# Weighting expert results when they leave PSUM, and summing four of six of them on TensorE, in a one-core decoder layer

**Profile.** How to read it: one execution, slowest core, us unless ns; L and a number is a source line. 1 busy time by engine, 2 the same in 40 slices (tenths; PEclk the granted TensorE clock), 3 DMA queues, 4 the chain that set the end, 5 groups by cost and what they waited for, 6 DMA issues and landing times.

```text
span 1100.6 us, 33853 instructions
## 1 busy us (share of the span) xinstructions
PE 912.5 (83%) x9048; PEld 786.3 (71%) x9048; DVE 804.5 (73%) x2626; ACT 414.6 (38%) x1061; POOL 553.4 (50%) x748
## 2 busy tenths in 40 slices
PE   6899999999789999999976999999999999960000
PEld 5788788877579888889864788888888888850000
DVE  6787778777467887887866767667766766637998
ACT  3555555555254444444421222222322323221112
POOL 1122222222237778777772466565555655663545
PEclk9999999999899999999996999999999999995555
DMA  9455665565113333333443677777777777628996
GB/s 300 130 180 172 187 183 163 167 189 177 53 51 110 120 114 114 119 113 109 145 160 111 181 218 227 227 230 222 217 226 230 219 230 226 193 81 281 290 300 202
DMA packets 145409, 197.17 MB, mean 179 GB/s; under 512 B 19421, under 2 KB 120278, under 8 KB 145368
## 3 DMA queue, kind: packets, MB, share of 16 engines
q1 hardware_dynamic: 79592, 106.17, 32.3%
q0 software_dynamic: 20032, 51.55, 12.7%
q10 hardware_dynamic: 45744, 38.96, 12.3%
HBM read 105.76 MB, written 95.03 MB: 182 GB/s over the span
## 4 chain that ended last, share of the span: by engine, by line
PE 63%; DVE 11%; issue 8%; DMA 7%; POOL 4%; ACT 3%; ACTq 2%; DVEq 2%; POOLq 0%; SPq 0%
PE psum L831 8%; PE psum L808 7%; PE psum L581 6%; PE psum L812 4%; DMA arena<-expert_rows 4%; PE psum L825 4%; PE psum L762 4%; PE psum L841 4%; PE psum L640 3%; PE psum L570 3%; PE psum L594 3%; DMA arena<-expert_results 2%; PE psum L605 2%; PE psum L773 2%; PE psum L619 2%
## 5 line engine op out<-in xcount | busy, mean ns | idle before, releaser
L1136 POOL DMA_INDIRECT expert_results<-arena,udest x224 | 229.4, 1024 | 174.4 <-issue 144.8
L1118 POOL DMA_INDIRECT expert_rows<-row,dest x192 | 188.1, 980 | 55.3 <-issue 46.8
L1092 POOL TENSOR_TENSOR xnb<-xn,c_bout 128x256 f32<-128x256 f32 x32 | 23.4, 730 | 212.3 <-DVE ln_r L1219 202.5
L831 PE MATMUL psum<-uxt,arena 128*128 128x128 f32 x896 | 114.9, 281 | 0.0
L831 PEld LDWEIGHTS psum<-uxt,arena 128*128 128x128 f32 x896 | 104.2, 191 | 9.7 <-issue 9.7
L808 PE MATMUL psum<-arena 128*128 128x256 f32 x448 | 106.0, 380 | 1.3 <-issue 1.3
L1580 DVE COPY arena<-arena 128x512 f32 x224 | 86.0, 445 | 28.8 <-issue 26.9
L1564 DVE COPY arena<-arena 128x384 f32 x224 | 78.4, 374 | 36.9 <-issue 23.7
L1031 ACT ACTIVATE arena<-psum 128x512 f32<-128x512 f32 x56 | 33.5, 598 | 187.7 <-PE psum L812 147.0
L762 PE MATMUL psum<-x2t,c_sgu 128*128 128x128 f32 x768 | 98.4, 278 | 0.0
L762 PEld LDWEIGHTS psum<-x2t,c_sgu 128*128 128x128 f32 x768 | 93.7, 193 | 2.1 <-issue 0.4
(11 more groups left out here) (208 smaller groups left out, 1980.4 us busy)
## 6 DMA issues: line engine op xcount, KB each, us to landing
expert_rows<-zeros SPq DMA_DIRECT2D x64, 536.0 KB, 4.9
arena<-expert_rows ACTq DMA_DIRECT2D x224, 134.0 KB
arena<-expert_results SPq DMA_DIRECT2D x32, 768.0 KB, 6.0
arena<-in_w_experts SPq DMA_DIRECT2D x64, 256.0 KB
arena<-in_w_experts SPq DMA_DIRECT2D x64, 192.0 KB
xn<-in_x SPq DMA_DIRECT2D x32, 128.0 KB, 2.1
cbt<-in_ctx_t SPq DMA_DIRECT2D x32, 128.0 KB, 4.8
arena<-in_ctx SPq DMA_DIRECT2D x32, 128.0 KB, 2.1
```

The source lines that it names most:

```text
L831: m = pe.matmul(ps_hm[:, v * P:(v + 1) * P], uw[:, 4 * u + v, c * (IM + IQ):c * (IM + IQ) + IM], uxt[:, 8 * u + 2 * v + c, :], start=c == ...
L1118: pool.indirect_dma_start(listd, bass.IndirectOffsetOnAxis(ap=dest[u][:, j:j + 1], axis=0), row[u][:], None).then_inc(sem(f"scatter{u}"), 16)
L1136: pool.indirect_dma_start(yd, bass.IndirectOffsetOnAxis(ap=udest[u][:, v:v + 1], axis=0), uy[:, 4 * u + v, :], None, bounds_check=T * K - ...
```

**Timings so far.**

| | us |
|---|---|
| median of three runs | 1104.82 |
| lowest, highest | 1101.13, 1104.85 |
| span of the profiled execution | 1100.6 |
| the profiled execution's own time | not given; the median less the span is 4.2 |
| TensorE busy | 912.5 (83%) |
| VectorE busy | 804.5 (73%) |
| GpSimd busy | 553.4 (50%) |
| ScalarE busy | 414.6 (38%) |

**Computes.**

```python
probs = softmax(x @ gate_w.T)                   # 64 experts
topk_w, topk_idx = top_k(probs, 6)
topk_w = topk_w / sum(topk_w)
combine = sum(one_hot(topk_idx, 64) * topk_w[..., None], axis=1)
h = silu(einsum('th,eih->tei', x, experts_w1))
y = einsum('tei,ehi->teh', h, experts_w2)
routed_out = einsum('teh,te->th', y, combine)   # six results a token, weighted
out = routed_out + shared_out                    # then layernorm(x + out)
```

**Patch.** Four edits that belong together:

- The row grows from 268 to 274 floats. `w_exp` writes the six exponentials into the row, not into `weights`; they go with it to the expert list. `scatter` gets a wait for `wexp_done`. `weights` and its multiplication (L1529) go.
- VectorE's `place_mul` and `place_sum` pick the place and the exponential together (24 to 48 elements a row), and `place_int` makes a second, small copy, `uweight`.
- `y_evac` becomes four instructions of 128x256 with a per-row scale, and waits for `uweight`.
- In the last stage TensorE adds four of the six results in PSUM by multiplying with the identity; VectorE adds the fifth and sixth, and then multiplies by 1/`wsum` and adds `xall` in one instruction. Five VectorE instructions a tile in place of eight.

```diff
-ROW = D + 2 * K
+ROW = D + 3 * K
+ON_PE = 4
-        uplace = sb("uplace", [P, 4, K])
-        uplace_s = [sb(f"uplace_s{u}", [P, 4]) for u in range(2)]
+        uplace = sb("uplace", [P, 4, 2, K])
+        uplace_s = [sb(f"uplace_s{u}", [P, 4, 2]) for u in range(2)]
+        uweight = [sb(f"uweight{u}", [P, 4]) for u in range(2)]
+        ps_sum = [psum[:, i, 0:D] for i in range(4)]
 # TensorE, after quads(...)
+            def sum_results(k, u):
+                t = 4 * k + u
+                pe.wait_ge(*ld("y6_ld", k, u))
+                pe.wait_ge(*ev("e_first", t - 4))
+                for j in range(ON_PE):
+                    m = pe.matmul(ps_sum[u], ident[:], y6[u][:, j, :], start=j == 0, stop=j == ON_PE - 1)
+                m.then_inc(sem("es_ready"), 1)
+            tiles(pe, [(0, sum_results)], ways=4)
 # ScalarE
-                act.activation(slot(weights, t), top[u][:, 0:K], ACT.Exp, bias=ntop[u][:],
+                act.activation(row[u][:, D + 2 * K:ROW], top[u % 2][:, 0:K], ACT.Exp, bias=ntop[u % 2][:],
                                accum_out=wsum[:, bass.ds(t, 1)]).then_inc(sem("wexp_done"), 1)
 # y_evac
-                act.activation(uy[:, 4 * u:4 * u + 2, :], ps_uy[:, 0:2, :], ACT.Copy)
-                act.activation(uy[:, 4 * u + 2:4 * u + 4, :], ps_uy[:, 2:4, :], ACT.Copy).then_inc(sem("y_evac"), 1)
+                act.wait_ge(*ev("uweight_done", 2 * k + u))
+                for v in range(4):
+                    m = act.activation(uy[:, 4 * u + v, :], ps_uy[:, v, :], ACT.Identity, scale=uweight[u][:, v:v + 1])
+                m.then_inc(sem("y_evac"), 1)
 # GpSimd, scatter
+                pool.wait_ge(*ev("wexp_done", t))
 # VectorE
-            done(dve.tensor_tensor(weights[:], weights[:], winv[:].unsqueeze(2).to_broadcast([P, NT, K]), ALU.mult))
-                dve.tensor_tensor(uplace[:], umatch[:], ur[:, 4 * u:4 * u + 4, D + K:ROW], ALU.mult)\
+                dve.tensor_tensor(uplace[:], umatch[:].unsqueeze(2).to_broadcast([P, 4, 2, K]),
+                                  ur[:, 4 * u:4 * u + 4, D + K:ROW].rearrange("p v (a k) -> p v a k", a=2), ALU.mult)\
 # place_int
-                dve.tensor_scalar(udest[u][:], uplace_s[u][:], float(NOWHERE), None, ALU.add)\
+                dve.tensor_scalar(udest[u][:], uplace_s[u][:, :, 0], float(NOWHERE), None, ALU.add)\
                    .then_inc(sem("udest_done"), 1)
+                dve.wait_ge(*quad("y_evac", 2 * k + u - 2))
+                dve.tensor_copy(uweight[u][:], uplace_s[u][:, :, 1]).then_inc(sem("uweight_done"), 1)
 # last stage, in place of add_slot
+            def add_first(k, u):
+                t = 4 * k + u
+                dve.wait_ge(*ev("es_ready", t))
+                dve.wait_ge(*ld("y6_ld", k, u))
+                dve.wait_ge(*ev("ln3_done", t - 4))
+                dve.tensor_tensor(ln["ln3", u][0][:], ps_sum[u], y6[u][:, ON_PE, :], ALU.add).then_inc(sem("e_first"), 1)
+            def add_second(k, u):
+                dve.wait_ge(*ev("e_first", 4 * k + u))
+                dve.tensor_tensor(r[:], r[:], y6[u][:, ON_PE + 1, :], ALU.add).then_inc(sem("e_second"), 1)
+            def add_weighted(k, u):
+                dve.wait_ge(*ev("e_second", t))
+                dve.scalar_tensor_tensor(r[:], r[:], winv[:, bass.ds(t, 1)], slot(xall, t), ALU.mult, ALU.add)\
+                   .then_inc(sem("ln3_sum"), 1)
-            tiles(dve, [(2, sums3), (0, add_slot(0)), (1, add_slot(3)), (2, mean3), (0, add_slot(1)), (1, add_slot(4)),
-                        (0, add_slot(2)), (1, add_slot(5))], ways=4)
+            tiles(dve, [(1, add_weighted), (0, add_first), (1, sums3), (0, add_second), (1, mean3)], ways=4)
```

More of the change, by code:

```diff
@@ L309, in decoder_layer @@
         wsum, winv = (sb(n, [P, NT]) for n in ("wsum", "winv"))
-        weights = sb("weights", [P, NT, K])
         pair_ve, pair_nm, pair_rs, pair_sh = ([sb(f"pair_{n}{u}", [P, 2]) for u in range(2)] for n in ("ve", "nm", "rs", "sh"))
@@ L552, in _ @@
                    "cr_ready", "x2t_ready", "lg_ready", "gu_ready", "rank_ready", "sd_ready",
-                   "ux_ready", "h_ready", "y_ready")
+                   "ux_ready", "h_ready", "y_ready", "es_ready")
             pe.wait_ge(sem("qkv_consts"), n_qkv)
@@ L956, in apply2 @@
                 act.wait_ge(*ev("xsh_done", t - 4))
-                act.activation(row[u][:, D + K:ROW], slot(places, t), ACT.Copy)
+                act.activation(row[u][:, D + K:D + 2 * K], slot(places, t), ACT.Copy)
                 act.wait_ge(*ev("pair_done", t + 2))
@@ L990, in w_exp @@
             def w_exp(k, u):
-                t = 2 * k + u
+                t = 4 * k + u
                 act.wait_ge(*ev("ntop_done", t))
-                act.activation(slot(weights, t), top[u][:, 0:K], ACT.Exp, bias=ntop[u][:],
+                act.activation(row[u][:, D + 2 * K:ROW], top[u % 2][:, 0:K], ACT.Exp, bias=ntop[u % 2][:],
                                accum_out=wsum[:, bass.ds(t, 1)]).then_inc(sem("wexp_done"), 1)
@@ L1008, in _ @@
                         (4, top6_float), (0, two(w_evac)), (1, two(scale_shift)), (3, two(lg_evac)), (4, two(th_g)),
-                        (4, two(w_exp))], ways=4)
+                        (4, w_exp)], ways=4)
             act.preload_act_table(ACT.Silu)
@@ L1163, in _ @@
                    "rank_read", "dest_done", "sg_done", "sh_done", "xsh_done", "xb_kept", "a_kept", "ux_evac", "w1_copied", "w2_copied",
-                   "udest_done", "uplace_done", "uplaces_done", "ln3_sum", "ln3_stat", "ln3_mv")
+                   "udest_done", "uweight_done", "uplace_done", "uplaces_done", "e_first", "e_second", "ln3_sum", "ln3_stat", "ln3_mv")
             dve.wait_ge(sem("bias_consts"), n_bias)
@@ L1585, in place_sum @@
                 dve.wait_ge(*ev("uplace_done", q))
-                dve.wait_ge(*ev("udest_done", q - 2))
+                dve.wait_ge(*ev("uweight_done", q - 2))
                 dve.tensor_reduce(uplace_s[u][:], uplace[:], AX, ALU.add).then_inc(sem("uplaces_done"), 1)
@@ L1591, in place_int @@
                 dve.wait_ge(sem(f"y_out{u}"), 64 * k + 16)
-                dve.tensor_scalar(udest[u][:], uplace_s[u][:], float(NOWHERE), None, ALU.add)\
+                dve.tensor_scalar(udest[u][:], uplace_s[u][:, :, 0], float(NOWHERE), None, ALU.add)\
                    .then_inc(sem("udest_done"), 1)
+                dve.wait_ge(*quad("y_evac", 2 * k + u - 2))
+                dve.tensor_copy(uweight[u][:], uplace_s[u][:, :, 1]).then_inc(sem("uweight_done"), 1)
             quads(dve, [(3, copy_down), (2, place_sum), (1, ux_evac), (1, place_match), (1, place_mul), (1, copy_up_later),
                         (3, place_int)], (copy_up_later,), packed)
[L1599 to L1613, removed]
+            def add_first(k, u):
+                t = 4 * k + u
+                dve.wait_ge(*ev("es_ready", t))
[3 more added lines that the diff above has]
+            def add_second(k, u):
+                r = ln["ln3", u][0]
+                dve.wait_ge(*ev("e_first", 4 * k + u))
+                dve.tensor_tensor(r[:], r[:], y6[u][:, ON_PE + 1, :], ALU.add).then_inc(sem("e_second"), 1)
+            def add_weighted(k, u):
+                t = 4 * k + u
+                r = ln["ln3", u][0]
+                dve.wait_ge(*ev("e_second", t))
+                dve.scalar_tensor_tensor(r[:], r[:], winv[:, bass.ds(t, 1)], slot(xall, t), ALU.mult, ALU.add)\
+                   .then_inc(sem("ln3_sum"), 1)
             def sums3(k, u):
```

**Effect.** New time over old: 0.9881, so faster.

The kernel after took 1086.71 us (median of 4 runs, 1085.19 to 1091.27), the kernel before in the same comparison 1102.97 (4 runs, 1098.6 to 1104.85): a ratio of 0.9881 with a 95% interval of 0.985 to 0.9912. That is faster by 16.3 us; I had forecast 13.1, and 1091.7 us. The profiled execution's span fell from 1100.6 to 1084.4.

A forecast was written before the change was run, and what follows sets the result against it. VectorE was taken to bound the last stage, TensorE the expert stage. Last stage -14.2, ScalarE +0.5, VectorE +0.5, router +0.1 sum to -13.1: 1104.8 becomes 1091.7 us, range 1082 to 1104.

The forecast's parts named there:

- The last stage: From its first load to the end: 16.6 + 27 x 2.6 + 6.8 = 93.6 us against 107.8, so -14.2.
- VectorE's share: Last stage: three additions of 0.40 go, 2.91 - 1.20 = 1.7 us a tile, and VectorE stops being the bound.
- The ring of four buffers: Last stage: landing 6.0, issue 0.4, TensorE's sum 1.9, VectorE 1.7; 10.0 / 4 = 2.5 a tile, taken as 2.6.
- My landing of 6.0 to 6.4: Last stage, a load's time to land: today's median 6.0 us gives 2.5 a tile, 6.4 gives 2.6.
- The upper one: Rival, last stage: transfers saturate at today's highest mixed rate, 320 GB/s, 2.87 us a tile; 1099.0 us; chance 0.17.
- The lower one: Rival, last stage: transfers run as in the opening, 416 GB/s, 2.21 us a tile; 1081.2 us; chance 0.10.
- The clock: TensorE, last stage: first tile 3.9 us at half clock, second about 2.9, the rest 1.9 at full clock.
- The sign that I took for it: Earlier trace: full clock kept with TensorE busy 1.62 of 2 us, lost after a stretch with 0.44 of 2.
- the clock's falling again and again: Rival, last stage: half the tiles at 3.9 us, others at 2.2, mean 3.05; 1103.9 us; chance 0.08.
- The eviction: ScalarE's `y_evac`, expert stage: four instructions take 1.6 us instead of 1.08; +0.5, uncovered at the stage's very end.
- Ahead of the last stage: Expert and router stages: +0.5 for ScalarE, +0.5 for VectorE (bounds 0 and 3), +0.1 for the router stage.
- What lies around the span: Time outside the profiled span: 4.2 us, taken between the span of 1100.6 and the median of the runs.

The follow-up runs named there:

- the earlier release: The kernel after, each of the four buffers given back after VectorE's second addition instead of after `add_weighted`: 1089.26 us, ratio 0.9899.
- the kernel with the 24 matmuls: The kernel after with 24 unread matmuls of constants on TensorE ahead of the last stage's sums: 1091.64 us, ratio 0.9907.
- before again: The kernel before, unchanged, run once more for a second profile: 1100.65 us.
- the plain eviction: The kernel after with the two plain copies of before in `y_evac`, results left unweighted: 1089.16 us, ratio 0.9882.
- ninth experiment: The kernel before, six weighted additions a tile on VectorE, with eight buffers instead of four: 1096.22 us, ratio 0.9968.
- eighth: The kernel after with eight buffers, VectorE adding all six results plainly and TensorE none: 1089.86 us, ratio 0.9901.
- the first experiment: The kernel after without TensorE's sums: results weighted at eviction, VectorE adds all six with four buffers: 1101.69 us, ratio 1.0004.

**Why the prediction was right, and where it was not.**

**The last stage: right, and for the most part by its terms.** 93.6 forecast, 93.5 measured, 91.3 in the second profile. The same kernel differs by 2 us from itself, so that 93.5 came out to 0.1 is luck. VectorE stopped being the bound (13.26 of 20 us, 66%), its idle time lies before the addition that reads PSUM, and the pace was 2.59 for 2.6 (2.50 in the second profile). The opening was 16.4 for 16.6: the first load took 4.5 instead of 4.1 and TensorE needed about 3.4 for the first sum at the half clock instead of 3.9, so two misses cancelled. The end was 7.1 for 6.8.

**VectorE's share was mis-sized.** I counted three additions of 0.40 off 2.91 and left the others at their price. The plain ones are spaced 0.33 to 0.34 apart; eight buffers showed the whole of it. It did not move the forecast, as VectorE was not the bound, but it means that the gain has two halves: with VectorE alone the stage fell from 107.8 and 109.1 to 102.9 and 100.6 (6.7 on the mean), and TensorE's four sums brought it to 93.5 and 91.3 (another 9.4).

**The ring of four buffers was the right bound with the wrong arithmetic inside.** That it binds is shown by eight buffers: 3.4 us less up to tile 4's statistics and 0.38 less on each tile. But of what the earlier release saved nothing could be seen. Loads in flight (landing over pace) were 2.0 to 2.7 in the kernels of four buffers: 6.0 / 3.03 = 2.0 before, at 293 GB/s; 5.2 / 2.61 = 2.0 with six sums on TensorE, at 355; 6.1 / 2.50 and 5.8 / 2.41 = 2.4 in after's two profiles, at 361 and 373; 6.7 / 2.48 = 2.7 with the early release, at 371. Eight buffers had 13.2 / 2.12 = 6.2 at 418. So within four buffers the rate does not follow the loads in flight, and what lies between 2.7 and 6.2 wasn't tried, nor how much of the step comes of the other place in SBUF. My landing of 6.0 to 6.4 held, but it is not a constant of the load: 768 KB took from 5.2 to 13.2 us at the median, by the kernel around them.

**The transfer rivals.** The upper one, 2.87 a tile at a full share, is refuted: after shows 367 GB/s where it said 320. The lower one, 2.21, is where eight buffers go. The Trainium skill, "DMA: Bandwidth & Descriptors", section Specifications, puts the limit between HBM and a core at about 358 GB/s; 418 over 40 us of mixed traffic speak against it as a limit for a core that works alone, as this one does, and the measurement decides.

**The clock.** It kept 1.00 from 1000 to 1080, as forecast, with TensorE busy for 15.55 of 20 us. The sign that I took for it, 1.62 of 2 us, is not borne out as a measure: in after TensorE waited for up to 1.9 us at every fourth tile or so, where I had reckoned with gaps of 0.7, and kept the clock all the same. Two stretches at the full clock, of after and of the early release (columns as in the earlier trace rows):

```profile
1048.00:1050.00 2.00, 0.34 (x3) 0.12 (x2) 1.47 (x5) 0.60 (x1) 0.92 (x4) 1.00 1.00 358
...
1014.50:1016.50 2.00, 0.00 (x0) 0.00 (x0) 1.66 (x5) 0.60 (x1) 0.72 (x4) 1.00 0.75 259
```

I had given the clock's falling again and again 0.08. In the eight profiles with sums on TensorE it fell once, for 3 us, in the kernel with the 24 matmuls, and there after a wait of 1.9 us like the others. So the danger was real and small, and why it fell there and not elsewhere no run shows. The Trainium skill, "TensorE: Matmul & The Clock Gate", section "HAM oscillation — how this bites in real kernels", describes that fall; here it is the exception and not each tile's lot.

**The eviction: size right, cost wrong.** 1.57 us for four, forecast 1.6. I added 0.5 for the end of the expert stage because "nothing covers it". In the kernel before something would have. In before again the last eviction ends at 981.21 and its quad's first scatter starts at 982.97, because GpSimd is still issuing the quad before, each scatter 1.29 after the last:

```profile
980.62 0.59 ACT L1032 ACTIVATE arena<-psum 128x512 f32<-128x512 f32 x1
981.68 0.98 POOL L1136 DMA_INDIRECT expert_results<-arena,udest  x1 [0.30 <-issue]
982.97 0.98 POOL L1136 DMA_INDIRECT expert_results<-arena,udest  x1 [0.30 <-issue]
```

That is 1.76 us; where GpSimd is idle, in after, it is 983.68 to 984.54, 0.86. So 0.9 was there to spare. In after itself nothing covers the eviction, as GpSimd stands idle before that scatter, for 1.53 us and in the second profile for 1.43. Yet from the start of the last `b_down` matmul to that of the last scatter it is 6.7 and 7.0 us there, against 7.1 before in both profiles and 7.1 with the plain eviction. So the 0.5 is not to be seen in the sum.

**Ahead of the last stage** I had +1.1 in all, with bounds of 0 to 3 on VectorE's part alone. The first profile shows 1.9 less (990.9 for 992.8), the medians of all profiles 3.5 more. The first is the luck of one execution; with a start at the median the profiled execution would stand nearer to 1090 than to 1087, as the second profile of after does with 1089.41. The three other runs of the result took 1085.19, 1086.95 and 1091.27.

**What lies around the span was mis-sized.** I took 4.2 us for it, the distance to the median of the runs; in twelve of the thirteen profiled executions whose time is known it is 2.0 to 2.2 (1100.65 for a span of 1098.5, 1086.47 for 1084.4), in the other 2.5. With 2.1 my sum gives 1089.6. The errors are then all named: 2.1 here, 3.0 for the early start of the last stage (990.9 for 993.9), 0.1 for the stage.

**What to carry to other kernels.**

Before work is moved off an engine that is busy for 93% of a stage, ask how many loads are in flight: here the move gave 16 us and twice the buffers another 10 to 12 (by medians and by ratios), while buffers alone gave before only 5, because its engine was then the bound. Each is worth most after the other. And a DMA share of 1.0 is no proof that transfers are at their limit: it stood beside 355, 367 and 418 GB/s.

**What was not expected of the hardware.**

- A plain addition of two 128x256 tiles took VectorE 0.412 us and one with a per-row factor 0.474; the difference was paid in full by an engine without gaps.
- GpSimd's small operations got faster, without an edit to them, and not because VectorE was less busy. Groups of 1020 to 1070 us: before, ninth experiment (weighted additions), eighth (plain ones), after:

```profile
L1083 POOL TENSOR_TENSOR gn_nm<-gn_mv,minus 128x1 f32<-128x1 f32 x8 | 3.7, 462 | 0.0
...
L1088 POOL TENSOR_TENSOR gn_nm<-gn_mv,minus 128x1 f32<-128x1 f32 x10 | 4.6, 460 | 0.0
...
L1101 POOL TENSOR_TENSOR gn_nm<-gn_mv,minus 128x1 f32<-128x1 f32 x10 | 3.9, 392 | 0.0
...
L1092 POOL TENSOR_TENSOR ln_ve<-ln_mv,eps 128x1 f32<-128x1 f32 x10 | 1.9, 189 | 15.0 <-DVE ln_mv L1201 15.0
...
L1097 POOL TENSOR_TENSOR gn_nm<-gn_mv,minus 128x1 f32<-128x1 f32 x10 | 1.9, 186 | 0.0
```

  The pair of `ln_ve` and `gn_nm` took 340 and 462 ns before and 339 and 460 in the ninth experiment, where VectorE is busy for 94% and 99%. It took 278 and 393 in the first experiment and 278 and 392 in the eighth, at 87% and 99%. So it goes by the kind of addition beside it and not by the busy share. The Trainium skill, "GPSIMD Engine Reference", section Specifications, tells of SBUF interfaces shared with VectorE and of contention with its instructions that have two SBUF inputs. These numbers agree with it in part: in after the 186 and 189 ns stand beside fewer such instructions, with TensorE's sum read from PSUM. But weighted and plain additions both have two SBUF inputs, and why the former cost GpSimd more no run shows.
- Four matmuls of 128x256 by the identity start 0.43 us apart at the full clock, and a sum of six in float32 filled TensorE at 2.6 us a tile.
